# Limits searched in the bits of the logits, one start-up path for the first item, one-hot tables of half the size, and no join between the two halves of a kernel

## The chip, the cores and the metric

The kernel runs on one core of one Trainium2 chip. The metric is device time in microseconds (us). The engines are named as the profile names them: PE (TensorE; PEld are its weight loads), DVE (VectorE), ACT (ScalarE), POOL (GpSimd) and SP (SyncE, which here only issues DMAs).

## The reference, cut to what matters

Sixteen items (B) of 32 channels and 750 time steps pass through three blocks. The first two (token embedding with a two-sided exponential smoothing, then gated retention with 8 heads) make a 128-wide row per time step, and then an expert block follows:

```python
logits = x_flat @ Wr                      # 12000 rows, 8 experts
probs = jax.nn.softmax(logits, axis=0)    # over the rows
vals, idx = jax.lax.top_k(probs.T, C)     # C = 1024 rows for each expert
selected = x_flat[idx]
h = gelu(einsum('ecd,edf->ecf', selected, W1) + b1)
out_e = einsum('ecf,efd->ecd', h, W2) + b2
output = zeros.at[idx].add(vals[..., None] * out_e)
```

Each expert thus needs the exact set of its 1024 largest logits, ties taken in order of the row number.

## The kernel before, in words

The program has two halves, each an `nc.Block` in which every engine runs its own list of instructions and waits on semaphores. Nothing is scheduled by a tool: the order in the code of an engine is the order on that engine. Between the two blocks all five engines meet at a barrier.

**First half, set-up.** SP loads a first part of the constants, then the rest (`FIRST:`), ACT loads the inputs. DVE smooths block 0 (four items of 32 channels make one block of 128 partitions), PE makes its variances, and POOL takes the power -1/2 of them (`first_rstd`, line 731) in three pieces. DVE spreads the result over 32 columns (`spread_rstd`, 830), PE transposes it (`spread_units`, 472), DVE multiplies (`norm_rows`, 838), ACT copies (`keep_rstd`, 666), and then SP moves each item's 32 rows into `e_in` (`load`, 327), from which PE makes queries, keys, values and gates. While it waits PE runs matmuls without use (`keep_warm`, 394).

**First half, the items.** `step` of PE (552) handles item n and the projections of item n+1. ACT at last copies each item's logits (`keep_logits`, 675); SP writes the rows to DRAM, where they are gathered from later.

**Second half, the search.** For each expert the limit is found in 16 rounds. A round splits the current interval into four: DVE counts the values under two thresholds (line 1427, 1429), ACT counts with a Sign activation (1280, 1282), PE adds the counts over the 16 items (1151, 1156, 1159), DVE turns the sums into a new lower end (1435, 1438) and new thresholds (1409, called at 1441). Ahead of it stand a minimum and a maximum per expert over all logits (1393 to 1405), which set the first interval.

**Second half, ranks and lists.** `mark` compares the logits to the limits, PE counts and ranks (`count_items`, `rank`), DVE turns ranks into places (`place`, `split_places`). `hot` (1501) makes one-hot tables: `slot_hot` (place modulo 128, 128 columns) and `block_hot`, `block_val` (place divided by 128, 8 columns), and PE multiplies the two, tile by tile (`index`, 1201), into the list of row numbers. `list_out` (1533) writes that list.

**Second half, the experts.** Eight steps. POOL issues 8 gathers for the next expert (`take`, 1359) and 8 scatter-adds for this one (1379), four after each half of `y`. PE: transposes, the index matmuls of expert it+1, first layer (1235), second layer (1247). ACT: normalise, transposed copy, Gelu (1330). DVE: list of it+1, tables of it+2 (two thirds before the two halves of y, one third after), y (1584, 1588). An expert's adds wait until those of the former expert have landed (1377).

## Time and profile before

| what | value |
|---|---|
| three runs | 617.14, 617.19, 628.96 us, median 617.19 |
| the profiled execution's own time | 622.11 us |
| its span (first to last instruction) | 620.3 us |
| busy: PE / PE weight loads / DVE / ACT / POOL | 518.0 / 357.9 / 377.9 / 290.6 / 353.9 us |
| mean granted TensorE clock | 0.913 of full speed |

The stages, by the start of their first instruction: set-up 0 to 48.6 us (first score matmuls), items to 312, the join to 319, the search to 373, marks, ranks and the first list to 388.6 (the first gather), the experts to the end. A busy share over the whole span mixes these stages; what a change in one of them is worth is read from that stage and from the wait that ends last in it.

### The profile page before, as it was taken

The page shows a single profiled execution, that of the slowest core. Times are in us where ns is not written, and L with a number is a line of the kernel's source. Part 1 is how long each engine was busy: PE and PEld are TensorE (multiplying, and loading weights), DVE is VectorE, ACT ScalarE, POOL GpSimd, SP SyncE. Part 2 cuts the span into 40 slices and gives each one's busy share as a digit, 9 for nine tenths or more (in the row PEclk, how much of TensorE's full clock was granted, in tenths as well). Part 3 has the DMA queues.
Part 4 walks back from the last instruction along what each step waited for, and adds up shares of the span by engine and source line. Part 5 has one row for each costly group of instructions (what it writes and reads, how often), then busy time and mean ns, then how long its engine had stood idle before and what let it go on. Part 6 is the DMA issues. An engine that isn't in the chain of part 4 may idle for free. (4 is left out here: it accounts for less than half of the span.)

```text
span 620.3 us, 15127 instructions
## 1 busy us (share of the span) xinstructions
PE 518.0 (83%) x6275; PEld 357.9 (58%) x6275; DVE 377.9 (61%) x830; ACT 290.6 (47%) x621; POOL 353.9 (57%) x242
## 2 busy tenths in 40 slices
PE   5999999999999999999629885496978778787880
PEld 2546676777677767776526554355556465554560
DVE  5305449666876666666637888778755858564200
ACT  1125565556555656666214551146455453464630
POOL 9414675558665966666400000746777777777764
PEclk9999999989999999999958996579889797897995
DMA  6030011322233223331241000114253443434332
GB/s 245 0 85 6 4 39 50 87 67 72 64 85 79 70 75 86 81 80 54 78 118 54 2 0 2 38 38 61 48 75 65 63 79 50 70 65 63 40 29 22
DMA packets 45144, 37.05 MB, mean 60 GB/s; under 512 B 5842, under 2 KB 39186, under 8 KB 44948
## 3 DMA queue, kind: packets, MB, share of 16 engines
q1 hardware_dynamic: 33236, 25.82, 15.6%
q0 software_dynamic: 11264, 8.72, 10.5%
q10 hardware_dynamic: 576, 1.54, 0.6%
q8 instruction: 50, 0.82, 0.6%
q14 instruction: 18, 0.15, 0.1%
HBM read 12.86 MB, written 16.96 MB: 48 GB/s over the span
## 5 line engine op out<-in xcount | busy, mean ns | idle before, releaser
L728 POOL TENSOR_TENSOR prob<-prob,cst 125x1000 f32<-125x1000 f32 x48 | 106.1, 2210 | 94.8 <-ACT prob L631 94.8
L1379 POOL DMA_INDIRECT out<-y,idx_add x64 | 100.2, 1565 | 40.8 <-DVE y L1588 26.1
L1359 POOL DMA_INDIRECT taken<-rows_dram,idx x64 | 65.1, 1018 | 96.3 <-DVE idx L1543 77.1
L1235 PE MATMUL bank<-takenT,w_sb 128*128 128x512 f32 x128 | 74.8, 715 | 7.9 <-ACT hidden L1330 5.8
L1530 DVE TENSOR_TENSOR slot_hot<-numbers,bank 125x4096 bf16<-125x4096 bf16 x18 | 79.0, 4414 | 0.0
L631 ACT COPY prob<-ps_score 125x1000 f32<-125x1000 f32 x48 | 47.6, 992 | 51.5 <-PE ps_score L422 51.5
L1247 PE MATMUL bank<-w_sb,hidden 128*128 128x128 f32 x512 | 61.4, 278 | 8.6 <-ACT hidden L1330 8.6
L1247 PEld LDWEIGHTS bank<-w_sb,hidden 128*128 128x128 f32 x512 | 58.4, 192 | 17.4 <-ACT hidden L1330 16.9
L1330 ACT ACTIVATE hidden<-bank,b_sb 128x512 f32<-128x512 f32 x64 | 43.1, 686 | 43.7 <-PE bank L1235 42.7
L852 DVE TENSOR_TENSOR prob<-ps_score,cst 125x1000 f32<-125x1000 f32 x48 | 56.9, 1185 | 9.3 <-PE ps_score L422 9.3
L422 PE MATMUL ps_score<-q_pair,k_feat 32*125 32x250 f32 x768 | 55.7, 404 | 0.0
L1584 DVE TENSOR_TENSOR y_sum<-bank,b_sb 128x512 f32<-128x512 f32 x16 | 11.0, 690 | 71.8 <-PE bank L1247 71.6
L1208 PE MATMUL bank<-block_val,slot_hot 125*128 125x16 bf16 x768 | 28.3, 179 | 31.2 <-DVE slot_hot L1530 31.2
L448 PE MATMUL bank<-prob,v_split 125*32 125x125 f32 x1536 | 52.7, 278 | 0.0
L1235 PEld LDWEIGHTS bank<-takenT,w_sb 128*128 128x128 f32 x128 | 25.5, 223 | 45.8 <-ACT hidden L1330 29.6
L1208 PEld LDWEIGHTS bank<-block_val,slot_hot 125*128 125x128 bf16 x768 | 27.4, 118 | 32.2 <-DVE slot_hot L1530 24.4
L448 PEld LDWEIGHTS bank<-prob,v_split 125*32 125x32 f32 x1536 | 39.6, 111 | 8.3 <-issue 8.1
L865 DVE TENSOR_TENSOR attn<-bank,gate 128x250 f32<-128x250 f32 x48 | 19.9, 414 | 36.7 <-PE bank L448 36.7
L422 PEld LDWEIGHTS ps_score<-q_pair,k_feat 32*125 32x125 f32 x768 | 35.0, 186 | 11.7 <-issue 10.5
L888 DVE TENSOR_TENSOR k_tok<-bank,cst 125x256 f32<-125x256 f32 x48 | 18.7, 418 | 36.2 <-PE bank L491 36.2
L1299 ACT ACTIVATE takenN<-taken 128x128 f32<-128x128 f32 x64 | 26.3, 485 | 22.0 <-DMA taken<-rows_dram,idx 22.0
L491 PE MATMUL bank<-w_raw,e_in 34*125 34x256 f32 x192 | 36.2, 402 | 0.0
(179 smaller groups left out, 932.5 us busy)
## 6 DMA issues: line engine op xcount, KB each, us to landing
rows_dram<-row_sb SPq DMA_DIRECT2D x16, 404.3 KB
out<-row_sb SPq DMA_DIRECT2D x16, 375.0 KB
w_sb<-in_L_ffn_W SPq DMA_DIRECT2D x16, 256.0 KB, 2.8
r_in<-smooth SPq DMA_DIRECT2D x32, 93.8 KB, 3.5
e_in<-s_norm SPq DMA_DIRECT2D x32, 93.8 KB, 2.1
cst<-in_consts SPq DMA_DIRECT2D x1, 1674.5 KB
xin<-in_x ACTq DMA_DIRECT2D x4, 375.0 KB, 7.7
taken<-rows_dram,idx POOLq DMA_INDIRECT x64, 2.6
```

The costliest lines, as they stand in the source:

```text
L422: m = pe.matmul(ps_score[0:C, g, t * 2 * C:(t + 1) * 2 * C], k_feat[it % 2][rows, mine], q_pair[it % 2][rows, :, mine], start=True, stop=T ...
L448: m = pe.matmul(out[rows, t * C:(t + 1) * C], v_split[it % 2][:, first_of(b) + t, e * D + 32 * g:e * D + 32 * g + 32], prob[no % 2][:, g, ...
L631: act.copy(prob[no % 2][:, 2:4, :, :, :].rearrange("p g t e i -> p g (t e i)"), ps_score[0:C, 2:4, 0:BATCH * 2 * C]).then_inc(high_copied, 1)
L728: pool.tensor_tensor(high, high, const("mask", C).rearrange("p (g i) -> p g i", g=4)[:, 2:4, :].unsqueeze(2) .broadcast_to([C, 2, BATCH, 2 ...
L852: dve.tensor_tensor(prob[no % 2][:, 0:2, :, :, :].rearrange("p g t e i -> p g t (e i)"), ps_score[0:C, 0:2, 0:BATCH * 2 * C].rearrange("p ...
L1208: m = pe.matmul(ps_idx[:, 0:2 * G], slot_hot[it.slot][:, t // RUN, :, t % RUN], block_val[it.slot][:, t // RUN, :, t % RUN], start=(t == 0 ...
L1235: pe.matmul(ps_H[u % 2][:, :], w1_sb[it.slot][:, f * 128:(f + 1) * 128], takenT[:, k * 512:(k + 1) * 512], start=True, stop=True).then_inc ...
L1247: m = pe.matmul(ps_Y[k][:, g * D:(g + 1) * D], hidden[:, f, (4 * k + g) * 128:(4 * k + g + 1) * 128], w2_sb[it.slot][:, f, :], start=(f == ...
L1330: act.activation(hidden[:, f, k * 512:(k + 1) * 512], ps_H[u % 2][:, :], ACT.Gelu, bias=b1_sb[it.slot][:, f:f + 1]).then_inc(hidden_done, 1)
L1359: pool.indirect_dma_start(out=taken[it.slot][:, g, :], out_offset=None, in_=rows_dram[:, :], in_offset=bass.IndirectOffsetOnAxis(ap=idx[it ...
L1379: pool.indirect_dma_start(out=out_rows[:, :], out_offset=bass.IndirectOffsetOnAxis(ap=idx_add[it.slot][:, g:g + 1], axis=0), in_=y[it.slot ...
L1530: dve.tensor_tensor(slot_hot[it.slot][:, runs, :, :], slot_nos.broadcast_to([C, n, 128, RUN]), slots[:, runs].broadcast_to([C, n, 128, RUN ...
```

## The change

It joins several edits.

1. *Set-up.* POOL's first piece of block 0 is item 0's column alone. DVE, PE, ACT and SP get a path of their own for item 0 (`first_rows`, `rstd_first`, buffers `s_norm[1]` and `rstd_rows[1]`); the spreading of the whole block 0 goes behind item 0's gate matmuls. `keep_warm` falls from 8 + 11 + 4 + 4 matmuls to 2 + 5 + 2. The large load of constants waits for the first input.
2. *One block.* The second half is written into the same `nc.Block`; PE, DVE and SP wait for `logits_kept` instead of the barrier.
3. *Search.* Logits become integers that sort as the floats do; 8 rounds look at the upper 16 bits (`high`), 8 at the lower (`key_low`). Thresholds follow in one operation from the number of thresholds passed; the minimum and maximum ahead of the search go, the maximum for the softmax is made between rounds.
4. *Marks and ranks.* Two comparisons with one limit in place of three operations; groups 3 and 4 are marked, counted and ranked in the steps of experts 1 and 2.
5. *One-hot.* 64 slots and 16 places instead of 128 and 8. The order of DVE in an expert step changes, and ACT loads the Gelu table ahead of expert 0.

```diff
@@ unit_order / constants
-    order = [("n0", 0), ("n1", 0), ("w", 0), ("r0", 0), ("r1", 0)]
+    order = [("n0", 0), ("n1", 0), ("w", 0)]
...
+SLOTS = 64
+PLACES = CAP // SLOTS
+WIDTHS = [4.0 ** (ROUNDS - 1 - r) for r in range(ROUNDS)]
@@ sync
+            sp.wait_ge(x_in[0], 16)
             sp.dma_start(cst[:, FIRST:], consts[:, FIRST:]).then_inc(consts_in, 16)
...
+                if it:
+                    sp.wait_ge(normed, 2 * j + 2)
+                    sp.wait_ge(read["r1"], j + 1)
+                else:
+                    sp.wait_ge(first_normed, 2)
+                    sp.wait_ge(first_kept, 2)
+                source = j % 2 if it else 1
@@ tensor, set-up
-            keep_warm(8)
-            spread_units(0)
-            keep_warm(11)
+            keep_warm(2)
             pe.wait_ge(setup_act, 4)
+            pe.wait_ge(first_spread, 1)
+            for k in range(2):
+                for c in range(HALF):
+                    m = pe.transpose(ps_score[0:CH, k, chunk(c)], rstd_first[:, k * HALF + c, :], ident[0:C, 0:C])
+                m.then_inc(first_turned, 1)
+            keep_warm(5)
...
                 if n < 0:
-                    keep_warm(4)
+                    spread_units(0)
...
-                    keep_warm(4)
+                    keep_warm(2)
@@ gpsimd, first_rstd
+                if j == 0:
+                    for lo, hi in ((0, 1), (1, 2), (2, PER_BLOCK)):
+                        pool.tensor_tensor(rstd_tok[:, :, lo:hi], var_tok[:, :, lo:hi], ..., ALU.pow).then_inc(rstd1_done, 1)
+                    return
@@ vector, set-up
+            def first_rows():
+                dve.wait_ge(rstd1_done, 1)
+                dve.tensor_copy(rstd_first[:, :, :], rstd_tok[:, :, 0:1].broadcast_to([C, NC, CH])).then_inc(first_spread, 1)
+                for k in range(2):
+                    dve.wait_ge(first_turned, k + 1)
+                    dve.tensor_tensor(s_norm[1][0:CH, half_of(k)], ps_score[0:CH, k, 0:HALF * C],
+                                      smooth[0:CH, 0, half_of(k)], ALU.mult).then_inc(first_normed, 1)
@@ second half
-        block = ctx.enter_context(nc.Block())
...
+            pe.wait_ge(logits_kept, B)
@@ vector, search
+            for k in range(2):
+                mine = slice(k * HALF * C, (k + 1) * HALF * C)
+                dve.wait_ge(lg_copied, k + 1)
+                dve.tensor_scalar(sign_fill[:, mine], bits[:, mine], 31, 1, ALU.arith_shift_right, ALU.logical_shift_right
+                                  ).then_inc(key_step, 1)
+                dve.wait_ge(key_step, 2 * k + 1)
+                dve.tensor_tensor(keys[:, mine], bits[:, mine], sign_fill[:, mine], ALU.bitwise_xor).then_inc(key_step, 1)
+                dve.wait_ge(key_step, 2 * k + 2)
+                i = dve.tensor_scalar(high[:, mine], halves[:, mine, 1], HIGH_UNIT, None, ALU.mult)
...
-                dve.scalar_tensor_tensor(low[:, :], n_passed[:, :], now[:, 0:1], low[:, :], ALU.mult,
-                                         ALU.add).then_inc(round_step, 1)
-                dve.wait_ge(round_step, r * 4 + 4)
-                next_thresholds(1 - r % 2, narrower).then_inc(thresholds_set, 1)
+                dve.wait_ge(round_step, r + 1)
+                if not last:
+                    dve.scalar_tensor_tensor(thresholds_of(r + 1)[:, :], no_passed, WIDTHS[r], base[:, :], ALU.mult, ALU.add
+                                             ).then_inc(thresholds_set, 1)
+                elif phase == 0:
+                    dve.scalar_tensor_tensor(high_found[:, :], n_passed[:, :], HIGH_UNIT, high_base[:, :], ALU.mult, ALU.add
+                                             ).then_inc(dve_half, 1)
+                    dve.wait_ge(dve_half, 1)
+                    dve.scalar_tensor_tensor(key_low[:, :], high[:, :], high_found[:, 0:1], lows, ALU.subtract, ALU.add
+                                             ).then_inc(thresholds_set, 1)
@@ vector, expert step
-                if not last:
-                    hot(Item(it.no + 2, it.pair + 1, it.slot), (0,) if it.no == 0 else (0, 1))
-                if it.no == 0:
-                    place(3)
+                if it.no in (2, 3):
+                    place(it.no + 1)
+                    split_places(2 * it.no, 2 * it.no + 2, it.no + 2, 2 * it.no + 2)
+                if not last:
+                    hot(Item(it.no + 2, it.pair + 1, it.slot), (0,))
...
+                    if k == 0 and it.no in (1, 2):
+                        mark(it.no + 2)
+                    if k == 0 and not last:
+                        hot(Item(it.no + 2, it.pair + 1, it.slot), (1,) if it.no == 0 else (1, 2))
...
-                if not last:
+                if it.no == 0:
                     hot(Item(it.no + 2, it.pair + 1, it.slot), (2,))
@@ scalar
+            act.activation(scratch_act[:, 0:1], const("ones")[:, 0:1], ACT.Gelu)
```

How the instructions stand, at three places. First PE in the set-up, from the end of the variances (18.2 us in the profile) to item 0's gate matmuls, which read `e_in`. Before:

```order
L397 MATMUL ps_score<-cst 128x512 x8
L477 MATMUL bank<-cst,rstd_wide 128x125 [waits rstd_spread]
L477 MATMUL bank<-cst,rstd_wide 128x125 x2
L477 MATMUL bank<-cst,rstd_wide 128x125 [waits read_n0]
L397 MATMUL ps_score<-cst 128x512 x11
L499 MATMUL bank<-e_in,w_raw 128x375 [waits read_n1,e_loaded0,setup_act]
```

Now:

```order
L413 MATMUL ps_score<-cst 128x512 x2
L568 MATMUL ps_score<-cst,rstd_first 32x125 [waits first_spread,setup_act]
L568 MATMUL ps_score<-cst,rstd_first 32x125 x5
L413 MATMUL ps_score<-cst 128x512 x5
L515 MATMUL bank<-e_in,w_raw 128x375 [waits e_loaded0]
L515 MATMUL bank<-e_in,w_raw 128x375 [waits read_n0]
L502 MATMUL bank<-e_in,w_raw 128x375 [waits read_n1]
L502 MATMUL bank<-e_in,w_raw 128x375 [waits read_w]
L493 MATMUL bank<-cst,rstd_wide 128x125 [waits read_g0,rstd_spread]
```

The transposes ahead of the gates are item 0's own (32 rows out), 12 of the 19 matmuls without use are gone there, and the transposes of the whole block stand behind the gate and feature matmuls.

Second PE at the seam of the two halves. Before:

```order
L540 MATMUL bank<-o_rhs,attn 125x136 x5
L984 UNCONDITIONAL_BRANCH
L1128 UNCONDITIONAL_BRANCH [waits barrier_Pool_Activation_PE_DVE_SP_release]
L1132 MATMUL bank_0<-cst,logits 128x125 x3
L1132 MATMUL bank_1<-cst,logits 128x125 x3
L1137 MATMUL bank_2<-cst,edges 16x125 [waits edges_set]
```

Now:

```order
L556 MATMUL bank<-o_rhs,attn 125x136 x5
L1180 UNCONDITIONAL_BRANCH
L1185 MATMUL bank_0<-cst,logits 128x125 [waits logits_kept]
L1185 MATMUL bank_0<-cst,logits 128x125 x2
L1185 MATMUL bank_1<-cst,logits 128x125 x3
L1196 MATMUL bank_5<-cst 128x3 [waits thresholds_set]
```

The barrier's wait has gone; the transposes wait for ACT's copies of the logits, and the search's first matmul follows them.

Third DVE in the step of one expert, from the tables of the expert after next to the list of the next (`y` are the two halves of the result, `idx` the list). Before:

```order
L1530 TENSOR_TENSOR slot_hot<-numbers,bank_5 125x4096 [waits slots_kept]
L1530 TENSOR_TENSOR slot_hot<-numbers,bank_5 125x4096
L1575 TENSOR_SCALAR weight<-weight_exp,inv_sum 128x4 [waits weight_step,y_done]
L1582 COPY idx_add<-idx 128x8 [waits idx_done,added0]
L1584 TENSOR_TENSOR y_sum<-bank_6,b_sb 128x512 [waits y_ps]
L1588 TENSOR_TENSOR y<-y_sum,weight 128x512 [waits y_step]
L1575 TENSOR_SCALAR weight<-weight_exp,inv_sum 128x4 [waits weight_step,y_done]
L1584 TENSOR_TENSOR y_sum<-bank_7,b_sb 128x512 [waits y_ps]
L1588 TENSOR_TENSOR y<-y_sum,weight 128x512 [waits y_step]
L1530 TENSOR_TENSOR slot_hot<-numbers,bank_5 125x4096 [waits slots_kept]
L1536 TENSOR_SCALAR idx_tile<-bank_0 128x8 [waits idx_ps]
```

Now:

```order
L1615 TENSOR_TENSOR slot_hot<-numbers,bank_5 125x2048 [waits slots_kept]
L1661 TENSOR_SCALAR weight<-weight_exp,inv_sum 128x4 [waits weight_step,y_done]
L1668 COPY idx_add<-idx 128x8 [waits idx_done,added0]
L1670 TENSOR_TENSOR y_sum<-bank_6,b_sb 128x512 [waits y_ps]
L1674 TENSOR_TENSOR y<-y_sum,weight 128x512 [waits y_step]
L1615 TENSOR_TENSOR slot_hot<-numbers,bank_5 125x2048 [waits slots_kept]
L1615 TENSOR_TENSOR slot_hot<-numbers,bank_5 125x2048
L1661 TENSOR_SCALAR weight<-weight_exp,inv_sum 128x4 [waits weight_step,y_done]
L1670 TENSOR_TENSOR y_sum<-bank_7,b_sb 128x512 [waits y_ps]
L1674 TENSOR_TENSOR y<-y_sum,weight 128x512 [waits y_step]
L1621 TENSOR_SCALAR idx_tile<-bank_0 64x16 [waits idx_ps]
```

The last third of `slot_hot` stood between the second half of y and the next list; now all thirds stand ahead of the second half. Each third has half the columns, and the three block operations ahead of it (lines 1515, 1521 and 1523) have 1536 instead of 768.

## Rows read from the trace of the kernel before

**Rows 1.** Windows: stretch, length, busy (count) per engine, PEclk granted, DMA share, GB/s.
```profile
100.00:200.00 100.00, 98.41 (x1677) 70.93 (x1672) 72.77 (x176) 57.79 (x135) 63.46 (x33) 0.98 0.29 75
...
463.90:489.90 26.00, 20.60 (x185) 14.61 (x184) 17.84 (x17) 12.56 (x23) 20.17 (x17) 0.89 0.41 65
```

**Rows 2.** Chain of waits, one expert step: start, length, what.
```profile
482.17 4.34 DVE slot_hot L1530
```

**Rows 3.** Costliest groups: count, busy us, mean ns, idle before, releaser.
```profile
L1379 POOL DMA_INDIRECT out<-y,idx_add x64 | 100.2, 1565 | 40.8 <-DVE y L1588 26.1
```

**Rows 4.** Timeline of the set-up: start, length, engine, line, tile [idle before, releaser].
```profile
18.25 9.89 PE L397 MATMUL ps_score<-cst 128*128 128x512 f32 x16
...
18.82 6.21 POOL L739 TENSOR_TENSOR rstd_tok<-var_tok,cst 125x8 f32<-125x8 f32 x3 [2.98 <-DVE var_tok L826]
...
30.08 0.51 SPq L344 DMA_DIRECT2D e_in<-s_norm  x1
...
32.14 0.81 SPq L345 DMA_DIRECT2D e_in<-rstd_rows  x1
...
38.16 0.90 PE L499 MATMUL bank<-e_in,w_raw 34*128 34x375 f32 x4
...
39.62 3.70 PE L397 MATMUL ps_score<-cst 128*128 128x512 f32 x8
```

**Rows 5.** DMA issues of the page: KB each, median us to landing.
```profile
e_in<-s_norm SPq DMA_DIRECT2D x32, 93.8 KB, 2.1
```

**Rows 6.** Timeline of the seam between the halves.
```profile
311.83 0.23 ACT L677 COPY logits<-row_sb 125x48 f32<-125x48 f32 x1 [3.41 <-DVE row_sb L915]
314.17 4.33 SPq L356 DMA_DIRECT2D rows_dram<-row_sb  x1
...
319.01 1.12 PEld L1132 LDWEIGHTS bank<-cst,logits 125*128 125x128 f32 x6 [12.72 <-issue]
```

**Rows 7.** Timeline of the search: first round and last round.
```profile
324.53 0.92 ACT L1280 ACTIVATE scratch_act<-lg_rows,thresholds 128x750 f32<-128x750 f32 x1
...
369.99 0.92 ACT L1280 ACTIVATE scratch_act<-lg_rows,thresholds 128x750 f32<-128x750 f32 x1 [1.41 <-DVE thresholds L1409]
...
372.39 0.22 DVE L1438 SCALAR_TENSOR_TENSOR low<-n_passed,width,low 128x1 f32<-128x1 f32 x1
372.64 0.22 DVE L1409 SCALAR_TENSOR_TENSOR thresholds<-cst,width,low 128x3 f32<-128x3 f32 x1
```

**Rows 8.** Timeline from the first one-hot table to the first gather.
```profile
377.87 0.56 DVE L1515 TENSOR_TENSOR block_hot<-numbers,block 125x768 bf16<-125x768 bf16 x1
...
379.26 6.69 DVE L1530 TENSOR_TENSOR slot_hot<-numbers,slot 125x4096 bf16<-125x4096 bf16 x3
...
388.56 1.33 POOL L1359 DMA_INDIRECT taken<-rows_dram,idx  x1 [77.09 <-DVE idx L1543]
```

**Rows 9.** Timeline of the experts: a table load, and adds that waited.
```profile
407.77 1.28 ACT L1330 ACT_TABLE_LOAD   x1 [2.23 <-PE bank L1235]
...
418.71 1.63 POOL L1379 DMA_INDIRECT out<-y,idx_add  x1 [6.33 <-DVE y L1588]
...
430.00 1.55 POOL L1379 DMA_INDIRECT out<-y,idx_add  x1 [3.93 <-DVE y L1588]
...
598.42 1.55 POOL L1379 DMA_INDIRECT out<-y,idx_add  x1 [4.33 <-DVE y L1588]
```

**Rows 10.** Landing of the adds of line 1379.
```profile
DMA to landing us min/median/max: 3.3/3.4/4.9
```

**Rows 11.** Gathers of line 1359 (ns min/median/max); timeline rows beside one-hot work of DVE.
```profile
L1359 POOL DMA_INDIRECT taken<-rows_dram,idx x64: 940/944/2607, 388.6 to 577.2; - x64
...
390.20 2.61 POOL L1359 DMA_INDIRECT taken<-rows_dram,idx  x1 [0.30 <-issue]
...
488.03 1.56 POOL L1379 DMA_INDIRECT out<-y,idx_add  x1 [0.30 <-issue]
...
488.37 0.55 DVE L1515 TENSOR_TENSOR block_hot<-numbers,block 125x768 bf16<-125x768 bf16 x1
```

More of the change, by code:

```diff
@@ L11 @@
 U32 = mybir.dt.uint32
+I16 = mybir.dt.int16
+U16 = mybir.dt.uint16
 ALU = mybir.AluOpType
@@ L81, in unit_order @@
         if after:
+            if n < 0:
+                order += [("r0", 0), ("r1", 0)]
             order += [("u0", n + 1), ("u1", n + 1)]
@@ L995, in program @@
         scratch_act_part = s2("scratch_act_part", [128, T - DVE_PART])
-        edges = s2("edges", [C, 2, E])
-        least = s2("least", [C, E])
-        ends = s2("ends", [2 * E, 1])
-        ends_pair = s2("ends_pair", [2 * E, 2])
+        sign_fill = s2("sign_fill", [128, T], I32)
+        keys = s2("keys", [128, T], I32)
+        high = s2("high", [128, T])
+        key_low = s2("key_low", [128, T])
+        top_parts = s2("top_parts", [128, TOP_PARTS])
+        top_mine = s2("top_mine", [128, 1])
+        tops = s2("tops", [1, E])
+        less_tops = s2("less_tops", [1, B * E])
         neg_top = s2("neg_top", [128, 1 + E])
@@ L1003, in program @@
         inv_sum = s2("inv_sum", [128, E])
-        low = s2("low", [128, 1])
-        width = [s2(f"width{k}", [128, 1]) for k in range(2)]
-        thresholds = [s2(f"thresholds{k}", [128, 3]) for k in range(2)]
-        not_left = s2("not_left", [128, 4])
+        thresholds = [s2(f"thresholds{k}", [128, 4]) for k in range(3)]
+        base = s2("base", [128, 4])
+        high_base = s2("high_base", [128, 1])
+        high_found = s2("high_found", [128, 1])
+        high_int = s2("high_int", [128, 1], I32)
+        high_sign = s2("high_sign", [128, 1], I32)
+        high_bits = s2("high_bits", [128, 1], I32)
+        low_int = s2("low_int", [128, 1], I32)
+        limit = s2("limit", [128, 1], I32)
         counts = s2("counts", [128, 2])
@@ L1214, in _ @@
             index(item(1))
-            for k in range(2, len(GROUPS)):
-                count_items(k)
+            count_items(2)
             rank(2)
@@ L1288, in _ @@
                            accum_out=exp_sum[:, :]).then_inc(exp_done, 1)
-            for k in range(2):
+            for k, rows in enumerate((2 * B, 2 * B, 4 * B)):
                 act.wait_ge(totals_ps, k + 1)
-                act.copy(totals[0:2 * B, k:k + 1], banks[1][0:2 * B, k:k + 1]).then_inc(totals_kept, 1)
+                act.copy(totals[0:rows, k:k + 1], banks[1][0:rows, 32 + k:33 + k]).then_inc(totals_kept, 1)
             def normalise(it, k):
@@ new lines, in _ @@
+            halves = keys[:, :].bitcast(I16).rearrange("p (t h) -> p t h", h=2)
+            lows = keys[:, :].bitcast(U16).rearrange("p (t h) -> p t h", h=2)[:, :, 0]
+            bits = lg_rows[:, :].bitcast(I32)
+            for k in range(2):
+                mine = slice(k * HALF * C, (k + 1) * HALF * C)
[6 more added lines that the diff above has]
+                i = dve.tensor_scalar(high[:, mine], halves[:, mine, 1], HIGH_UNIT, None, ALU.mult)
@@ L1423, in _ @@
+            i.then_inc(thresholds_set, 1)
+            no_passed = n_passed[:, 0:1].broadcast_to([128, 4])
+            part = T // TOP_PARTS
             for r in range(ROUNDS):
-                now, narrower = width[r % 2], width[1 - r % 2]
+                phase, last = r // (ROUNDS // 2), r % (ROUNDS // 2) == ROUNDS // 2 - 1
+                source = high if phase == 0 else key_low
+                limits = thresholds_of(r)
                 dve.wait_ge(thresholds_set, r + 1)
-                dve.tensor_scalar(scratch[:, :], lg_rows[:, :], thresholds[r % 2][:, 0:1], None, ALU.is_lt, ALU.add,
+                dve.tensor_scalar(scratch[:, :], source[:, :], limits[:, 1:2], None, ALU.is_lt, ALU.add,
@@ L1542, in list_out @@
                 dve.wait_ge(idx_step, it.no + 1)
-                dve.tensor_tensor(idx[it.slot][:, :], idx_tile[:, :], ps_idx[:, 0:G], ALU.add).then_inc(idx_done, 1)
+                for upper in range(2):
+                    mine = slice(upper * G, (upper + 1) * G)
+                    i = dve.tensor_tensor(idx[it.slot][upper * SLOTS:(upper + 1) * SLOTS, :], idx_tile[:, mine],
+                                          ps_idx[0:SLOTS, mine], ALU.add)
+                i.then_inc(idx_done, 1)
             place(0)
```

253 lines of the change are left out of this document (137 added, 116 removed).

## The prediction

> **What bounds the kernel now.** I read the windows by stage first. From 100 to 200 us PE is busy 98.41 of 100 us [rows 1]: the items are bound by PE, and the change does not touch their order, so whatever the set-up gives or loses passes on whole. In one expert step of 26.0 us (463.9 to 489.9) no engine looks full: PE 20.60, POOL 20.17, DVE 17.84 [rows 1]. So I read the chain of waits next: one piece of every step is the last third of `slot_hot`, 4.34 us of DVE [rows 2], for which PE stands still before it can make the next list. But POOL's row says more: its 64 adds waited 26.1 us in all for DVE's y, 16 times [rows 3]. Between two issues that wait for nothing POOL still spends 0.30 us [rows 11]; the true waits are 26.1 - 16 x 0.30 = 21.3 us. POOL issues 16 indirect DMAs per expert one after another, and its waits are all that a faster DVE, PE or ACT can win there. **The experts are bound by POOL less 21.3 us**, whatever is halved on DVE. Set-up, seam and search are chains in which one engine hands to another; there I read the timeline.
>
> **Set-up.** POOL's power over 24 columns took 6.21 us in three pieces from 18.82 [rows 4]. The first piece now has 6 columns, 6.21 / 4 = 1.55 us, so item 0's chain starts 4.65 us sooner, at 20.4. From POOL's end (25.03) to the first `e_in` issue (30.08) passed 5.05 us [rows 4], some of it behind `keep_warm`. Taking those 5.05 us or half of them, the issue comes at 25.4 or 23.0; I take 24.3, since two `keep_warm` still stand in front. The four issues take 32.95 - 30.08 = 2.87 us [rows 4] and landing 2.1 [rows 5]: gate matmuls at 29.3 in place of 38.16, 8.9 us sooner. The wait is then for SP's landing, no longer for PE. Behind them 16 passes of `keep_warm` in two bouts of 3.70 us [rows 4] become 4 passes (1.85), and the block's transposes, products and copies come in between. That adds one short pass through PE, DVE and ACT, which I estimate at 3.5 by the 5.05 us of the same chain: 7.4 - 1.85 - 3.5 = 2 us more. Together 10.9, taken as **11 us**. The low end is 5: PE's matmuls without use took 0.62 us each from 18.25 on (16 in 9.89) against 0.46 later (8 in 3.70) [rows 4], so with fewer of them PE may still be at the lower of its two levels when the items begin. The high end is 13. The later large load of constants I cost at nothing: PE wants it only after the first norm matmuls, and the first input, with less beside it, can only be sooner. Without that cover the 18.82 moves back by what it is late.
>
> **Seam.** ACT's last logits copy ends at 312.06. SP's last row store is issued until 318.50 and PE starts at 319.01 [rows 6]: the barrier waited for SP. PE now waits for ACT alone and starts some 0.1 after 312.06: **6.9 us** (6.4 to 6.9). SP's weight loads still queue behind the store, but are wanted only after the first gathers, 70 us on; POOL's wait for the stores is covered in the same way.
>
> **Search.** From PE's start to the first round passed 324.53 - 319.01 = 5.52 us [rows 6, 7]. The minimum, maximum and their way through PE go. The transposes (weight loads of 1.12 us for both halves [rows 6]) and ACT's copies stay; then DVE makes three operations for each half of 375 columns. A pass over 750 columns took 0.92 on ACT [rows 7], so I take 0.5 for 375 on either engine: 0.7 (half the transposes and their end) + 0.5 (copy) + 6 x 0.5 + 0.5 of waits = 4.7. So **0.8 us** (0 to 1.5). In each of 16 rounds one dependent DVE step goes, 372.64 - 372.39 = 0.25 us [rows 7]: 4.0. The new small operations stand where DVE waits for PE's sums (ACT waited 1.41 us per round for the thresholds [rows 7], and DVE waits in that time too). Between the two phases DVE makes `key_low`, 750 columns, at 0.9 (ACT's pass) to 1.5; I take 1.0. Net **3.0 us** (1.5 to 4).
>
> **Limit to first gather.** The three block operations took 379.26 - 377.87 = 1.4 us and double; three `slot_hot` took 6.69 and halve [rows 8]: 3.3 - 1.4 = **1.9 us** (0.5 to 3.5; the shorter marking counts to the upper end).
>
> **Experts.** Of the 21.3 us of waits some remain. The first add waited 6.33 [rows 9]. Ahead of it go the marks and counts of two groups, one ranking on PE and a Gelu table load of 1.28 [rows 9], and POOL itself is not free before its 16 gathers are out; 0.5 us may remain (0 to 3). The second waited 3.93 [rows 9]: PE needs a whole transposed half, both layers and y for it, and only a ranking and two table loads go; 1.9 remains (1 to 3). In the last expert the wait was 4.33 [rows 9]; no gathers stand between the last two experts, and the adds must now wait for the former ones to land, 3.4 us from issue [rows 10], of which 2.5 remains (1.8 to 4). The gathers beside the first tables are slowed: one took 2.61 where the median is 0.944 [rows 11]. With tables of half the length I give back 1 of about 4 us. The longer block operations may hold some issues: 0.6 (below). 21.3 - 0.5 - 1.9 - 2.5 + 1 - 0.6 = **16.8 us** (9 to 21).
>
> That hold is where a rule meets a row. An add beside a `block_hot` of 0.55 us took 1.56, its mean is 1.565 [rows 3, 11]: nothing lost. But the gather that took 2.61 ran beside a tensor-tensor on two SBUF inputs. If each of the three block operations, now 2.8 us per step, held an issue for its full length, six steps would lose 17 us; by the add's row 0; I stand near the add's row, as these are the same operations. The Trainium skill, "SBUF — State Buffer", section "Who interferes with whom", has it that a tensor-scalar in a two-port mode locks GpSimd's descriptor writes out, but infers that a tensor-tensor does not. The row of 2.61 us speaks against that inference; by the rule only the tensor-scalar among the three would count, and the sum would be a few us shorter than forecast.
>
> **Sum.** 11 + 6.9 + 0.8 + 3.0 + 1.9 + 16.8 = 40.4 us. The profiled execution took 622.1 (span 620.3): 581.7. Its own time is 4.9 above the median of the three runs, 617.19; the same gain from the median gives 576.8, and I forecast **577 us**.
>
> **Rivals.**
> - *The set-up gives 4, not 11*: PE at the lower level, or `e_in` no sooner. For it: the slow first matmuls [rows 4]; against: the gate matmuls stood behind PE's own work. 584 us. Chance 0.14.
> - *The issues are held* by the longer block operations, as the gather of 2.61 was [rows 11]: half of 17 us, 577 + 8.5 = 585. By the Trainium skill's rule above it would be some 5 us, 582, an estimate with the tensor-scalar as a third of the 2.8 us. Chance 0.12.
> - *The change does not do what it says at the seam or in the search*: another wait takes the barrier's place (the branch into the second half still stands), and the bit search pays for its phase change and keys what it saves: 577 + 10 = 587. Chance 0.08.
> - *Slower*: in the expert steps PE now waits for POOL, falls to 1.2 GHz and stays. The granted clock in a step is 0.89 already [rows 1]. PE's 20.60 us are 18.3 at the full 2.4 GHz and 36.7 at half; POOL's step without waits is 8 x (1.565 + 0.30) + 8 x (0.944 + 0.30) = 24.9 [rows 3, 11]. So it decides once the granted clock in a step falls below 18.3 / 24.9 = 0.73. At half throughout: 577 + 6 x 12 = 649. Against: such a PE no longer waits, and the rows show that working it rises. Chance 0.02.
>
> The forecast (within 7 us) has 0.64. Adding the low ends of all terms gives 22 us, 595; the high ends 50, 567. Both at once is unlikely; the range 566 to 590 holds the forecast and the three near rivals. Two per cent, about what a measurement of this kernel tells from no change, is 12 us: 605. Faster 0.95, same 0.03, slower 0.02.
>
> **What would show it.** After: gate matmuls near 29 and score matmuls near 37 us; no gap of 7 us between the last logits copy and the transposes; rounds of 2.66 us in place of 2.9; POOL's waits for y near 5 us above the gaps, PE waiting for gathers rather than for `slot_hot`. Wrong would be: adds well over 1.6 us, a step still at 26, or a granted clock near a half in the steps.

## The result and the profile after

The changed kernel takes 597.63 us (median of four runs, 593.44 to 598.32), the kernel before 617.16 in the same session. The ratio on record is 0.9603, 95% interval 0.9556 to 0.965 (the two medians by themselves give 0.968). It is faster, but by half of what was forecast (19.5 us, not 40), and the time lies above the range of 566 to 590. Executions of one kernel differ with the granted clock (the kernel before took 617.0 us at 0.915 and 628.7 at 0.892), so a median can mix fast and slow runs, and a difference of a few us between two kernels is read from places in their profiled executions, one each.

The profiled execution took 598.32 us (span 596.5), 23.8 less than that of before. By places:

| term | forecast | measured | from |
|---|---|---|---|
| set-up, up to ACT's last logits copy | 11.0 | 11.2 | 312.06 to 300.83 |
| seam | 6.9 | 6.9 | 0.05 left of 6.95 |
| first round's start after PE's | 0.8 | 1.4 | 5.52 to 4.14 |
| first round to limit | 3.0 | -1.7 | 48.1 to 49.8 |
| limit to first gather | 1.9 | 0.7 | 15.9 to 15.2 |
| first gather to end | 16.8 | 5.3 | 231.7 to 226.5 |

(Measured terms: 23.8.) Three terms come out as forecast or better, three fall short. First the set-up, timeline of after, against [rows 4]:

```profile
18.17 6.22 POOL L764 TENSOR_TENSOR rstd_tok<-var_tok,cst 125x6 f32<-125x6 f32 x3 [2.33 <-DVE var_tok L856]
...
23.38 0.51 SPq L360 DMA_DIRECT2D e_in<-s_norm  x1
...
27.43 0.90 PE L515 MATMUL bank<-e_in,w_raw 34*128 34x375 f32 x4 [1.03 <-DMA e_in<-rstd_rows]
...
37.46 1.13 PE L438 MATMUL ps_score<-q_pair,k_feat 32*125 32x250 f32 x16
```

The gate matmuls start at 27.43 in place of 38.16 and wait for the landing of `e_in`; the scores start at 37.46, in place of 48.58, where I had written 37. At the seam, against [rows 6], PE follows ACT's copy at once:

```profile
300.60 0.23 ACT L697 COPY logits<-row_sb 125x48 f32<-125x48 f32 x1 [3.41 <-DVE row_sb L955]
300.88 1.12 PEld L1185 LDWEIGHTS bank<-cst,logits 125*128 125x128 f32 x6 [5.81 <-ACT logits L697]
```

Then the search: two of ACT's rounds at 1.2 GHz, and one at 2.4 GHz (timeline; the bracket is ACT's wait).

```profile
316.31 0.92 ACT L1342 ACTIVATE scratch_act<-high,thresholds 128x750 f32<-128x750 f32 x1 [2.35 <-DVE thresholds L1521]
...
320.14 0.92 ACT L1342 ACTIVATE scratch_act<-high,thresholds 128x750 f32<-128x750 f32 x1 [2.34 <-DVE thresholds L1521]
...
330.30 0.92 ACT L1342 ACTIVATE scratch_act<-high,thresholds 128x750 f32<-128x750 f32 x1 [1.10 <-DVE thresholds L1521]
```

A round takes 3.83 us here (316.31 to 320.14) and 2.60 later (327.70 to 330.30). The windows of after, then of before, give the granted clock (the number behind the five engines):

```profile
305.00:320.00 15.00, 14.96 (x47) 12.90 (x48) 8.91 (x36) 6.00 (x16) 0.00 (x0) 0.50 0.54 138
...
335.00:350.00 15.00, 14.12 (x76) 10.00 (x75) 12.19 (x52) 8.42 (x25) 0.00 (x0) 1.00 0.00 0
```

```profile
324.50:330.50 6.00, 6.00 (x18) 4.94 (x19) 4.57 (x19) 3.00 (x8) 0.00 (x0) 0.50 0.71 172
330.50:370.00 39.50, 33.94 (x163) 22.28 (x162) 33.88 (x148) 19.52 (x53) 0.00 (x0) 0.99 0.00 1
```

Before, two rounds ran at the half clock; after, six (305.02 to 327.70, 3.78 us each). At the half clock PE is busy without a break: there its passes without use stand in front of the counting matmuls.

Between the one-hot tables and the first gather PE takes the place of DVE, against [rows 8]:

```profile
361.28 3.49 DVE L1615 TENSOR_TENSOR slot_hot<-numbers,slot 125x2048 bf16<-125x2048 bf16 x3
...
362.65 5.91 PE L1268 MATMUL bank<-block_val,slot_hot 125*64 125x32 bf16 x96 [2.77 <-DVE slot_hot L1615]
...
368.60 0.17 DVE L1621 TENSOR_SCALAR idx_tile<-bank 64x16 f32<-64x16 f32 x1 [3.15 <-PE bank L1268]
370.04 1.85 POOL L1427 DMA_INDIRECT taken<-rows_dram,idx  x1 [69.80 <-DVE idx L1630]
```

The tables are ready at 364.77, but 96 index matmuls at 62 ns run on to 368.6. The page's groups of that line, and POOL's adds, which answer to [rows 3]:

```profile
L1447 POOL DMA_INDIRECT out<-y,idx_add x64 | 101.8, 1590 | 34.5 <-DVE y L1674 18.3
...
L1268 PE MATMUL bank<-block_val,slot_hot 125*64 125x32 bf16 x768 | 47.5, 215 | 7.8 <-DVE slot_hot L1615 7.8
L1268 PEld LDWEIGHTS bank<-block_val,slot_hot 125*64 125x64 bf16 x768 | 46.7, 156 | 9.0 <-issue 9.0
```

(215 and 156 ns are latencies that overlap; 47.5 us over 768 is the 62 ns of one.) With the 128-column tables, which an experiment below puts back, the same line has 27.6 us, 36 ns. The adds still wait 18.3 us (11 waits, gaps included). Three steps of after, from one expert's first gather to the next (439.44, 466.69 and 520.05), against [rows 1]:

```profile
439.44:466.69 27.25, 25.98 (x199) 18.56 (x198) 15.50 (x28) 12.58 (x22) 20.32 (x17) 0.88 0.38 63
466.69:494.69 28.00, 26.38 (x187) 17.67 (x185) 17.01 (x28) 14.01 (x24) 21.14 (x17) 0.87 0.39 61
520.05:545.25 25.20, 23.66 (x185) 17.35 (x184) 10.44 (x15) 12.00 (x22) 20.32 (x16) 0.91 0.43 67
```

DVE fell from 17.84 to between 10 and 17 us, as meant, but PE rose from 20.60 to 23.7, and to 26 in the first two. PE ranks groups 3 and 4 at 425.5 to 430.6 and at 452.8 to 457.9, and POOL comes late by it a window later. From the start of one list on PE to the next pass 27.35 and 27.34 us with a ranking (lists at 404.77, 432.12 and 459.46) and 25.4 to 25.8 behind them, against POOL's 24.9. In all this PE waits only for ACT (7.4 us from 404 to 545 us), never for DVE or for a gather. The waits that remain at the first and the last expert, against [rows 9]:

```profile
396.51 1.63 POOL L1447 DMA_INDIRECT out<-y,idx_add  x1 [4.24 <-DVE y L1674]
406.13 1.55 POOL L1447 DMA_INDIRECT out<-y,idx_add  x1 [2.42 <-DVE y L1674]
...
574.52 1.55 POOL L1447 DMA_INDIRECT out<-y,idx_add  x1 [4.29 <-DVE y L1674]
```

The whole chain that ended last, in which the items are too, puts most of the span on PE: by engine, from the page,

```profile
PE 72%; DVE 9%; ACT 9%; issue 4%; POOL 3%; DMA 1%; SPq 0%; ACTq 0%; DVEq 0%; POOLq 0%
```

### The profile page after: what moved, and what is told of

Its sections match the earlier page's. It is cut to its first block, busy times and chain, and to the rows that moved or that the text cites. A ratio compares the mean times of both kernels' runs of the same rounds, so it can differ in the third digit from the quotient of the medians.

```text
span 596.5 us, 15023 instructions
## 1 busy us (share of the span) xinstructions
PE 526.7 (88%) x6244; PEld 376.8 (63%) x6244; DVE 336.7 (56%) x800; ACT 289.3 (48%) x624; POOL 354.7 (59%) x242
## 3 DMA queue, kind: packets, MB, share of 16 engines
q0 software_dynamic: 11264, 8.72, 11.2%
## 4 chain that ended last, share of the span: by engine, by line
PE 72%; DVE 9%; ACT 9%; issue 4%; POOL 3%; DMA 1%; SPq 0%; ACTq 0%; DVEq 0%; POOLq 0%
PE bank L1294 11%; PE bank L1306 10%; PE bank L1268 8%; PE ps_score L438 8%; PE bank L464 7%; PE bank L507 5%; PE bank L454 4%; PE bank L556 3%; PE bank L1192 3%; ACT hidden L1397 3%; PE bank L502 2%; PE bank L515 2%; PE bank L550 2%; ACT scratch_act L1342 2%; ACT L1397 2%
## 5 line engine op out<-in xcount | busy, mean ns | idle before, releaser
L1447 POOL DMA_INDIRECT out<-y,idx_add x64 | 101.8, 1590 | 34.5 <-DVE y L1674 18.3
L1294 PE MATMUL bank<-takenT,w_sb 128*128 128x512 f32 x128 | 76.2, 728 | 6.9 <-ACT hidden L1397 4.8
L1294 PEld LDWEIGHTS bank<-takenT,w_sb 128*128 128x128 f32 x128 | 26.0, 228 | 45.7 <-ACT hidden L1397 29.0
L1268 PE MATMUL bank<-block_val,slot_hot 125*64 125x32 bf16 x768 | 47.5, 215 | 7.8 <-DVE slot_hot L1615 7.8
L1268 PEld LDWEIGHTS bank<-block_val,slot_hot 125*64 125x64 bf16 x768 | 46.7, 156 | 9.0 <-issue 9.0
L438 PEld LDWEIGHTS ps_score<-q_pair,k_feat 32*125 32x125 f32 x768 | 35.0, 186 | 12.0 <-issue 10.7
L1615 DVE TENSOR_TENSOR slot_hot<-numbers,bank 125x2048 bf16<-125x2048 bf16 x18 | 40.6, 2279 | 0.0
L1192 PE MATMUL bank<-cst 128*128 128x256 f32 x96 | 36.9, 503 | 0.0
L641 ACT ACTIVATE q_pair<-bank,cst 128x375 f32<-128x375 f32 x64 | 33.7, 591 | 2.6 <-PE bank L502 2.6
```

The source lines that it names most:

```text
L438: m = pe.matmul(ps_score[0:C, g, t * 2 * C:(t + 1) * 2 * C], k_feat[it % 2][rows, mine], q_pair[it % 2][rows, :, mine], start=True, stop=T ...
L1192: pe.matmul(banks[7][:, 0:256], const("centre"), const("projections")[:, 0:256], start=True, stop=True)
L1268: m = pe.matmul(ps_idx[0:SLOTS, 0:2 * PLACES], slot_hot[it.slot][:, t // RUN, :, t % RUN], block_val[it.slot][:, t // RUN, :, t % RUN], st ...
L1294: pe.matmul(ps_H[u % 2][:, :], w1_sb[it.slot][:, f * 128:(f + 1) * 128], takenT[:, k * 512:(k + 1) * 512], start=True, stop=True).then_inc ...
L1447: pool.indirect_dma_start(out=out_rows[:, :], out_offset=bass.IndirectOffsetOnAxis(ap=idx_add[it.slot][:, g:g + 1], axis=0), in_=y[it.slot ...
```

## Experiments

My theory after the result: the index matmuls, whose price I had left as it was, filled PE, so that PE and not POOL bounds the experts; and the search lost its gain to the half clock after PE's standing still at the seam. Rivals: the marks and ranks moved into two steps hold y by their order; POOL's issues bound all; the low clock would come anyway.

Two places differ between profiles that no edit touches there. All kernels below have the set-up and the items of the changed one, but ACT's last logits copy ends between 297.2 and 300.4 us (300.83 in after). And four of them (wide, without marks, padded, old tables) have the search of after, but theirs begins with four, three, six and six slow rounds. From the first gather to the end the profiles repeat better: 226.5 us in after, 226.4 without passes at the start of a round and 226.5 with the barrier. So the experiments on the index are read there.

**A wide index** (`e1_wide`). Two neighbouring runs of tiles stand one behind the other in memory with one step, so one matmul can take both:

```diff
-  m = pe.matmul(ps_idx[0:SLOTS, 0:2 * PLACES], slot_hot[..][:, t // RUN, :, t % RUN], block_val[..][:, t // RUN, :, t % RUN], ...)
+  # every second run u
+  m = pe.matmul(ps_idx[:, 0:4 * PLACES], slot_flat[:, u * SLOTS:(u + 2) * SLOTS, t % RUN],
+                block_flat[:, u * 2 * PLACES:(u + 2) * 2 * PLACES, t % RUN], ...)
+  # list_out: rows 0-63 of the first 32 columns plus rows 64-127 of the last 32
```

> The changed kernel, but one index matmul takes the slots of two neighbouring runs at once: 48 matmuls with a 128-column stationary operand and 64 moving columns per list, in place of 96 with 64 and 32; VectorE adds the two halves of the result, two more small operations per list. Theory A (PE is full in the expert steps, and the index at 62 ns each, 5.9 us per list, is what filled it): index near 2 us per list, the first gather 2.6 us sooner, the two steps of 27.25 and 28.0 us back near POOL's 25, the others hardly changed, about 9 us less: 589 us. Theory B (the marks and ranks that now stand in those two steps hold y by VectorE's and PE's order, whatever the index costs): only the first gather and the first add come sooner, 3 to 4 us: 594. Theory C (POOL's own issues are the bound): 597.

(The edit also moves the sums of groups 3 and 4 to other columns of their bank.) Measured: 588.56 us (ratio to before 0.949, 0.940 to 0.958), the median of 583.15, 584.96, 592.16 and 593.67; the profile is of the first. Steps of 25.71, 25.46, 25.02, 25.14; a list costs 3.2 us of PE, not 2. All adds that waited, from the timeline, and the steps at 431.50 and 457.00 by windows:

```profile
388.77 1.63 POOL L1453 DMA_INDIRECT out<-y,idx_add  x1 [1.59 <-DVE y L1684]
398.39 1.55 POOL L1453 DMA_INDIRECT out<-y,idx_add  x1 [2.41 <-DVE y L1684]
559.90 1.55 POOL L1453 DMA_INDIRECT out<-y,idx_add  x1 [2.51 <-DMA out<-y,idx_add]
```

```profile
431.50:457.00 25.50, 23.38 (x175) 17.58 (x175) 18.26 (x32) 12.76 (x23) 20.60 (x17) 1.00 0.41 67
457.00:482.00 25.00, 22.21 (x151) 15.54 (x150) 15.45 (x22) 13.95 (x24) 20.14 (x16) 1.00 0.41 68
```

Theory A holds: the two steps are near POOL's 25, and PE needs 22.96 us from list to list with a ranking (422.28 to 445.24). That the median meets its 589 is luck, as the runs lie 3.6 to 5.4 us to either side of it. The marks and ranks are still in those steps and hold nothing, so B falls; C falls. From the first gather (364.94) to the end of the span (581.1) now pass 216.2 us: 10.3 less than in after and 15.5 less than before, where 16.8 was forecast. The last wait is now for the landing of the adds, 2.5 us. The chain that ended last has changed sides:

```profile
PE 44%; POOL 25%; issue 12%; DVE 10%; ACT 5%; DMA 2%; SPq 0%; DVEq 0%; ACTq 0%; POOLq 0%
```

**The width alone** (`e5_pad`): the same 96 matmuls of 32 moving columns, 84 of them with a stationary operand of 128 columns whose upper half is not used.

```diff
-  m = pe.matmul(ps_idx[0:SLOTS, 0:2 * PLACES], slot_hot[..][:, u, :, t % RUN], ...)
+  m = pe.matmul(ps_idx[0:rows * SLOTS, 0:2 * PLACES], slot_flat[:, u * SLOTS:(u + rows) * SLOTS, t % RUN], ...)  # rows = 2, or 1 in the last of 8 runs
```

> The changed kernel with the index matmuls' stationary operand padded to 128 columns: 84 of the 96 per list load the slots of the next run beside their own (those 64 rows of the result are not used), with 32 moving columns as in the change; 12 stay at 64. Theory A (the price hangs on the stationary operand's width: 128 columns load in less time than 64): 84 matmuls near 38 ns and 12 at 62, 3.9 us per list in place of 5.9; with 2 us less of PE per list most of what the wide index gave comes back, 592. Rival B (it hangs on the moving columns, 32 in place of 16): 5.9 us per list as before and 597.

Measured: 585.86 us (0.940, 0.930 to 0.950), the median of 582.26, 584.88, 586.85 and 592.25: Theory A, and more than it says. By forms:

```profile
L1270 PE MATMUL bank<-block_val,slot_hot 125*128 125x32 bf16 x672 | 28.2, 193 | 8.3 <-DVE slot_hot L1618 8.3
L1270 PE MATMUL bank<-block_val,slot_hot 125*64 125x32 bf16 x96 | 10.0, 220 | 0.0
L1270 PEld LDWEIGHTS bank<-block_val,slot_hot 125*128 125x128 bf16 x672 | 25.5, 117 | 9.3 <-issue 8.0 <-DVE slot_hot L1618 0.6
L1270 PEld LDWEIGHTS bank<-block_val,slot_hot 125*64 125x64 bf16 x96 | 7.6, 151 | 0.8
```

A stationary operand of twice the columns makes the matmul cheaper: 42 ns in place of 62 by busy time (28.2 us over 672, overlaps with the other form counted twice), 33 in place of 60 from one start to the next, and the weight load shorter, 117 ns against 151. The Trainium skill, "TensorE: Matmul & The Clock Gate", section "Weight-path perf modes — Fast Weight Load (FWL) and DoubleRow", says that the fast weight load is on when the number of weights is 128 and their type is not FP32. The trace agrees as far as it goes, with 117 ns against 151; the mode itself is not among its rows.

It gained 12 us by the medians where 5 were expected. The profiles lie 13.4 us apart: 3.2 of that stand ahead of the last logits copy, which the edit does not touch, and 8.7 behind the first gather (217.8 us in place of 226.5). Besides the shorter lists a second price of the narrow list shows there. PE's timeline of one list and what follows, after (where the first layer's matmuls are L1294) and then padded (L1297):

```profile
459.46 5.94 PE L1268 MATMUL bank<-block_val,slot_hot 125*64 125x32 bf16 x96
465.33 3.78 PE L1294 MATMUL bank<-takenT,w_sb 128*128 128x512 f32 x4
469.55 2.37 PE L1294 MATMUL bank<-takenT,w_sb 128*128 128x512 f32 x4 [0.43 <-ACT hidden L1397]
```

```profile
424.25 4.33 PE L1270 MATMUL bank<-block_val,slot_hot 125*128 125x32 bf16 x96
428.43 1.96 PE L1297 MATMUL bank<-takenT,w_sb 128*128 128x512 f32 x4
431.67 1.98 PE L1297 MATMUL bank<-takenT,w_sb 128*128 128x512 f32 x4 [1.28 <-ACT hidden L1400]
```

(The list of after one step earlier, at 432.12, reads as the one shown.) The list itself is 1.6 us shorter and the eight matmuls behind it 2.2: in the narrow kernel the granted clock falls in or right behind each list (0.87 to 0.91 over a step), with padding it stays at 1.00 from 406 to 498 us and falls at the last two lists. How much of the gain each brings alone was not separated.

**No marks in the steps** (`e3_nomarks`): groups 3 and 4 are not marked, counted, ranked or placed, which leaves work of PE and of DVE out.

```diff
-  if it.no in (1, 2): count_items(it.no + 2) ... rank(it.no + 2)        # PE
-  if it.no in (2, 3): place(it.no + 1)                                  # DVE
```

> The changed kernel without the marks, counts, ranks and places of the last two groups of experts; experts 4 to 7 take the places of experts 2 and 3 instead (that part of the computation is left out). Theory A (PE's sum per step): each of the two steps loses some 2.6 us of PE work, comes back to 25.2 us, 5 us less: 593. Theory C (POOL's adds slowed beside VectorE's one-hots make these steps long): both stay near 27 and the time near 597.

Measured: 594.1 us (0.955, 0.950 to 0.961), nearer Theory A; the two steps by windows:

```profile
434.50:459.90 25.40, 23.68 (x185) 17.13 (x184) 13.84 (x22) 12.63 (x23) 20.55 (x16) 0.90 0.44 67
459.90:486.30 26.40, 24.81 (x185) 17.36 (x184) 14.52 (x20) 13.11 (x24) 21.50 (x17) 0.89 0.40 65
```

With 2.3 and 1.6 us less of PE's busy time the steps lose 1.8 and 1.7 us (25.46 and 26.34): PE's sum again. DVE lost 1.7 and 2.5 us of work as well, but neither kernel lets PE wait for DVE in these steps. From list to list PE takes 25.4 to 25.9 us here, 27.35 with the marks. Either the marks or the dear index alone would nearly have fitted under POOL's 25; both together did not.

**The old tables** (`e6_hot128`): `SLOTS = 128`, shift by 7, all else as changed.

```diff
-SLOTS = 64
+SLOTS = 128
```

> The changed kernel with the one-hot tables of the kernel before (128 slots and 8 places); all else as changed, the moved marks and ranks too. Theory A (halving the tables gave VectorE time that the index took back on PE): index 3.5 us per list again, one third of slot_hot 4.4 us, PE waits for it again, steps of 26 us and more, 225 us from the first gather to the last add in place of 220: 602. Rival B (PE's index took all of it): the same time, 598. Rival C (the index costs more than the tables gave): under 595.

Measured: 598.22 us (0.962, 0.954 to 0.970), rival B: halving the tables, as it was done, was worth nothing that can be told from the noise; from the first gather to the last add's end pass 220.7 us, in after 219.9. But the bound is another. PE waits for DVE again: 2.75 and 2.74 us for the counts of the two groups, whose copy stands behind two thirds of `slot_hot` (4.4 us each), and once 3.30 us for the last third of a table. Its two long steps take 29.0 and 28.9 us; without ranks PE needs only 22.2 to 22.9 us from list to list, and the last two full steps take 25.4 and 25.3. So the tables gave DVE what the index took on PE. The groups of that kernel show both sides of the exchange:

```profile
L1615 DVE TENSOR_TENSOR slot_hot<-numbers,bank 125x4096 bf16<-125x4096 bf16 x18 | 79.0, 4412 | 0.0
...
L1268 PE MATMUL bank<-block_val,slot_hot 125*128 125x16 bf16 x768 | 27.6, 178 | 14.7 <-DVE slot_hot L1615 14.7
```

**The seam.** `e7_barrier` puts the barrier back:

```diff
         stage1.close()
+        body.close()
+        body = ExitStack()
+        block = body.enter_context(nc.Block())
```

> The changed kernel with the barrier between the two halves back. Theory A (the low clock is a stretch that begins with PE's standing still and whose length counts from there, so that a longer wait at the seam uses up part of it): the transposes start 6.9 us later, but only two or three rounds of the search are slow in place of six, so 2 to 3 us more: 600. Rival B (the terms add): the rounds are as slow as without it, 6.9 us more: 604.5.

Measured: 603.32 us (0.971, 0.965 to 0.978), 5.7 more: nearer B. In its profile, whose span is only 2.9 longer, PE waits 12.56 us at the seam in place of 5.61, 6.9 more, so the seam's term was real. Four rounds are slow in place of six, which gives back 2.5, as Theory A has it; but the wide kernel had four with no barrier, so that this comes of the longer wait is not shown.

`e2_seam` lets PE work where it stood still:

```diff
+            for k in range(16):
+                pe.matmul(banks[7][:, 0:256], const("centre"), const("projections")[:, 0:256], start=True, stop=True)
             pe.wait_ge(logits_kept, B)
```

> The changed kernel, but PE makes 16 matmuls without use between the last output matmul and the logits' transposes, where it stood still for 5.6 us. Theory A (PE's standing still at the seam brings the granted clock to a half, and six rounds of the search then take 3.8 us in place of 2.6): the clock stays at 2.4 GHz, all rounds take 2.6, 7 us less: 590.5. Rival B (the clock falls in the search anyway, because its rounds leave PE waiting): the slow rounds come, only later, and the time stays near 597.

Measured: 596.93 us (0.961, 0.955 to 0.967), rival B by the time and in between by the trace: the clock stayed up through the seam and fell a little later, behind the 2.95 us in which PE waited for DVE's keys:

```profile
293.60:300.50 6.90, 6.90 (x34) 6.03 (x33) 2.79 (x20) 1.08 (x4) 2.65 (x2) 1.00 0.35 97
301.00:304.30 3.30, 0.35 (x4) 0.12 (x2) 2.45 (x7) 1.06 (x3) 0.00 (x0) 0.98 0.35 88
304.30:315.30 11.00, 11.00 (x36) 9.20 (x36) 6.75 (x28) 4.49 (x13) 0.00 (x0) 0.54 0.67 149
```

Three slow rounds at the start and one later in place of six, the transposes 1.2 us behind the logits because the passes were too many, and 1.0 us lost again from the first gather on (227.5 against 226.5). So the clock came down with the gap at the seam filled; filling that gap alone does not hold it. Whether the wait for the keys brought it down is not shown by this run alone.

**No passes at the start of a round** (`e4_nofill`; one at the end of each round stays):

```diff
-                keep_warm(2)

                 pe.wait_ge(counted_act, r + 1)
```

> The changed kernel without the two matmuls without use that open each round of the search. Theory A (at 1.2 GHz a slow round is long because these passes, 2 us there, stand before the counting matmuls): rounds at the low clock take about 2.9 us in place of 3.84, but the clock then never rises in the search, so that all 16 take that: 1 to 2 us less, 596. Rival B (the low clock itself makes the round): rounds of 3.8 throughout, 12 us more: 610.

Measured: 596.31 us (0.959, 0.952 to 0.966), Theory A by the trace. The rounds take 3.0 us at 1.2 GHz (4.0 where the phases change):

```profile
301.40:349.00 47.60, 36.67 (x127) 31.09 (x127) 34.78 (x136) 23.84 (x65) 0.00 (x0) 0.50 0.18 44
```

The passes thus cost 0.84 us in each slow round and buy 0.4 in each fast one: over six slow and ten fast rounds that is 1.0 us lost. The time agrees (1.3 shorter), but the runs of either kernel spread by more than that.

**A version that beats both** (`e8_fill`): the wide index, and passes without use at every place where PE stood still (12 at the seam, 5 while DVE makes the keys, 4 and 9 ahead of the first two lists).

```diff
+            for k in range(12): pe.matmul(banks[7][:, 0:256], ...)      # before the logits' transposes
+            keep_warm(5)                                                 # before the rounds
+            filler(4, banks[3])
             index(item(0))
+            filler(9, banks[3])
             index(item(1))
```

> The wide index of the experiment before, and matmuls without use wherever PE stood still: 12 passes at the seam, 5 behind the logits' transposes, 4 and 9 before the first two lists. Theory A (PE's waits bring the clock down, and the low clock costs some 5 us in the search and 3 in the first expert): the clock stays at 2.4 GHz from the seam to the first expert, 8 us less than with the wide index alone: 580. Rival B (the fill of the seam alone gave 0.7 us): the clock falls all the same and fill at half speed stands in the way: 588 or more.

Measured: 579.68 us (0.934, 0.925 to 0.943), 18 us less than the changed kernel. That is Theory A's number, but not its mechanism: the clock did not stay up. It was 1.00 at the seam, 0.89 in the search and 0.87 in the first lists and the first expert:

```profile
298.00:304.00 6.00, 4.76 (x24) 3.30 (x22) 4.37 (x13) 2.68 (x7) 0.17 (x1) 1.00 0.35 96
304.00:350.00 46.00, 42.10 (x198) 30.45 (x198) 35.33 (x144) 24.99 (x67) 0.00 (x0) 0.89 0.17 44
350.00:400.00 50.00, 44.41 (x309) 31.91 (x307) 33.40 (x67) 18.00 (x38) 28.19 (x23) 0.87 0.22 44
```

Most of the 18 us is the wide index. Against that kernel's two shorter runs (583.15 and 584.96) the fill gives some 4 us, not the 9 of the medians; in the profiles the way from the last logits copy to the first gather is 1.7 us shorter (62.9 against 64.6), the rest 0.5 (215.7 against 216.2).

**The fill with the narrow index** (`e9_fillonly`, the last diff on the changed kernel) **and with the padded one** (`e10_padfill`).

> The changed kernel with the fill of the experiment before (12, 5, 4 and 9 matmuls without use at the seam, behind the transposes and before the first two lists) and the index as changed. Theory A (index and clock at the seam are two separate terms): the search and the first expert gain what they gained there, 8 us, the two long steps stay at 27 and 28: 589. Rival B (PE's narrow index eats what the clock gives, since PE is the bound right from the first list): first gather sooner, but most of it lost again before the last add, 594.

Measured: 597.87 us (0.964, 0.957 to 0.972): no gain at all, beyond rival B. From the last logits copy to the first gather the profile gains 2.0 us (67.2 against 69.2): the clock held through the first seven rounds and then fell at 326 us, and four rounds behind the change of phase were slow. From the first gather on it loses 1.6 (228.1 against 226.5): the first add waited 5.75 in place of 4.24, and the two steps took 27.3 and 28.0 as in after. The nine passes ahead of the second list end about 1.2 us after the first part of its table is made: where PE is late, passes of its own stand in its way.

> The padded index and the fill together. Theory A (the terms add): from 585.9 by the 8 us that the fill gave with the wide index: 578, near the wide index with fill (579.7). Rival B (the padded index leaves PE fuller, 4.3 us per list in place of 3.2): 582 or more.

Measured: 580.5 us (0.941, 0.934 to 0.948), between the two and nearer B: 5.4 us less than the padded kernel's median. In the profiles all of it lies between the last logits copy and the first gather (62.0 us against 67.7, with one slow round at the start in place of six) and none behind (217.7 against 217.8). As the slow rounds differ without an edit too, and the ratios to before (0.941 and 0.940) show no gain, what the fill is worth by itself stays open.

## Why the prediction was wrong, point by point

- **Set-up and seam: right** in place and in sum. In the set-up two misses cancelled, which is luck: the gate matmuls came 10.7 us sooner, not 8.9, and the rest up to the scores gave 0.4, not 2. PE was at the low level there (0.83 of full speed from 30 to 60 us), and on the path: the passes just ahead of the scores took 3.25 us where 1.85 was forecast, and held the scores, whose inputs were ready at 36.1, until 37.46. So the rival "the set-up gives 4" had its mechanism in part, but not its price. Other profiles of the same set-up and items are up to 3.6 us shorter at the seam, so the 11.2 is one draw.
- **Search: the mechanism was right, the sum wrong.** At 2.4 GHz rounds take 2.60 us (2.66 forecast) and `key_low` 1.0. What failed is that I carried before's number of slow rounds over in silence: its trace had two, the changed kernel six, which cost about 7 us against 2. The number is not fixed by the kernel (three to six for the same search, above). The prediction did ask about the granted clock, but in the set-up and the expert steps, not here.
- **Limit to first gather: short by 1.2.** DVE's part gave more than written (2.2 us on the tables, 1.2 on the marks and ranks ahead of them); the price left out was the index, which now ends 3.8 us after the tables are ready (364.77 to 368.6), in the kernel before 1.3. From the tables to the first gather it lost 2.7.
- **Experts: this is the step that failed.** The sentence was "The experts are bound by POOL less 21.3 us, whatever is halved on DVE". It needed PE to keep its slack, and the part on the change never priced the index matmuls, whose operands the change had halved in one and doubled in the other direction; nor did it give the moved counts and ranks their 1.9 us of PE. By PE's sum in a step with ranks, 20.6 + 2.4 for the index + 1.9 for the ranking = 24.9: no slack was left against POOL's 24.9, before any wait. Measured were 26.1 us busy, 27.3 with PE's waits for ACT. The term gave 5.3 in place of 16.8. The wide index gives 10.3 of the missing 11.5 back: 3.3 up to the third set of gathers, 4.8 in the two long steps, 2.8 in the last expert, less 0.6 between. With the index cheap again (`e1_wide`) the same term measured 15.5, its waits 1.3, 2.1 and 2.2 us above the gap of 0.30 against 0.5, 1.9 and 2.5: the reasoning about POOL held, the step before it did not.
- **The rivals.** "Issues held": the adds' mean went from 1.565 to 1.590 us, 1.6 us in all; three adds beside the doubled block operations took 1.86 to 2.26 us, where before none took over 1.71. So it happened, and was small. "The change does not do what it says at the seam or in the search" was half right: the seam gave its 6.9, the search paid its saving back, but through slow rounds and not through keys or the change of phase. "PE falls to 1.2 GHz and stays" was the nearest in kind, yet with another mechanism: no fall that stays, but a PE too full. None of the four was PE as the bound at full work, which decided it.
- Both medians and profiles show the miss; the profile of before ran 4.9 us over its median and that of after 0.7, so by profiles the gain is 23.8 and by medians 19.5.

## What to carry to other kernels

When tables are halved on one engine, price the other engine's instructions on the new shapes before calling its slack safe: a smaller operand can cost more per instruction. Add up each engine's work per step with everything that is moved into it, and compare the sums, not the waits alone: waits show who is late today, sums show who can be late next. And a search or list stage in which PE only counts should be costed at both clock levels, with the number of steps at the low one taken as open.

## What the runs showed that I had not expected

- From one index matmul with its own weight load to the next start pass 33 ns with 128 stationary and 16 moving columns, 33 with 128 and 32, 62 with 128 and 64, and 60 with 64 and 32 (medians over the lists of the old tables, padded, wide and changed kernels). Each was the same at a granted clock of 0.50 and of 1.00.
- With 64 stationary columns the granted clock fell in or right behind each of the six lists of the expert steps, though PE was busy there without a gap. With 128 and 32 or 64 moving columns it stayed at 1.00 for longer (windows from 406 to 482 us of the wide, 407 to 484 of the padded kernel), but fell at the last two lists, at 497.9 us of the padded kernel with PE busy without a gap too. So that the width alone decides is not shown.
- Passes without use that are to hold the clock make a round longer while it is low (3.84 us against 3.0 without them), so with six slow rounds of 16 they came out some 1.0 us dear.
